# Mixing stage: head weights side by side, o in wide products whose halves DVE adds, tiles of o between halves of u

### What is the reference?

```python
V = jnp.einsum('bshd,hde->bshe', vh, Wh)          # vh: context, Wh: head weights
...
A = jnp.maximum(jnp.abs(masked.sum(axis=0)), 1.0) # one matrix for all batches
O = jnp.einsum('hst,bthe->bshe', A, V).reshape(b, s, dim)
mu = O.mean(axis=-1, keepdims=True)
var = O.var(axis=-1, keepdims=True)
Y = (O - mu) / jnp.sqrt(var + GN_EPS) * gn_gamma + gn_beta
W = jax.nn.relu(x @ wg_w)
return W * Y @ wo_w
...
x = x + jnp.tanh(g_xattn[0]) * _L0_xattn_ref(_layernorm(x, axis=-1), ctx_2048, ctx_2048, ...)
x = x + jnp.tanh(g_ffn[0]) * _L0_ffn_ref(_layernorm(x, axis=-1), ...)
```

### What was edited?

High and low head weights lie side by side, so that the high part of u meets both in one product of 256 columns; the low part of u meets the high weights in one of 128 columns. A tile of o then fills both banks of `o_ps`, as two halves that DVE copies and adds into `nrm`; statistics and norm of o read `nrm`. TensorE makes the first tile of o, half of the next u, the second tile of o, and the other half of u after z has been turned. The logits go to the first bank of the projection instead of that of the turned x, later among its products. The low part of split x reads the turned x from PSUM, and DVE's list is in another order. Renames of the weights and new semaphores are left out.

```diff
--- before.py
+++ after.py
@@ -586,6 +586,7 @@
 
         u_ps = pb("u_ps", [P, 2, DIM])
         o_ps = pb("o_ps", [P, 2, DIM])
+        o_parts = o_ps[:, :, :].rearrange("p b (h r d) -> p (b h) r d", h=2, r=2)
         t_ps = pb("t2_ps", [P, 2, DIM])
         y_ps = pb("y_ps", [P, 2, DIM])
 
@@ -689,8 +692,7 @@
             def norm_o(b):
                 act.wait_ge(o_scale, b + 1)
                 for q in range(2):
-                    wait(act, z_ready, 2 * b + q - 1)
-                    act.activation(nrm[:, q, :], o_ps[:, q, :], ACT.Identity, bias=o_rstd[:, q, 1:2],
+                    act.activation(nrm[:, q, :], nrm[:, q, :], ACT.Identity, bias=o_rstd[:, q, 1:2],
                                    scale=o_rstd[:, q, 0:1]).then_inc(n_ready, 1)
 
             def root_x(b):
@@ -759,8 +761,15 @@
                 dve.scalar_tensor_tensor(out=x1[:, q, :], in0=y_ps[:, q, :], scalar=gates[:, 2:3],
                                          in1=x_in[:, kof(b, q), q, :], op0=ALU.mult,
                                          op1=ALU.add).then_inc(x1_ready, 1)
-                dve.wait_ge(x1_ready, 2 * b + q + 1)
-                return dve.bn_stats(x_stats[:, q, :], x1[:, q, :])
+
+            def sum_o(b, q):
+
+                dve.wait_ge(o_made, 2 * b + q + 1)
+                wait(dve, z_ready, 2 * b + q - 1)
+                high = nrm[:, q, :].rearrange("p (h d) -> p h d", h=H)
+                dve.tensor_copy(high, o_parts[:, :, 0, :]).then_inc(o_copied, 1)
+                dve.wait_ge(o_copied, 2 * b + q + 1)
+                dve.tensor_tensor(high, high, o_parts[:, :, 1, :], ALU.add).then_inc(o_summed, 1)
 
             parity = [0]
 
@@ -782,30 +791,36 @@
 
                 n = links_before(b)
                 has_x, has_o = is_between(b - 2, 0, B), is_between(b, 0, B)
+                if has_x:
+                    parity[0] = k
+                    residual(b - 2, 1)
+                if has_o:
+                    sum_o(b, 0)
+                if has_x:
+                    dve.wait_ge(x1_ready, 2 * b - 2)
+                    dve.bn_stats(x_stats[:, 1, :], x1[:, 1, :]).then_inc(chain, 1)
+                    n += 1
                 if is_between(b - 3, 0, B):
                     keep_logits(b - 3)
                 if has_x:
-                    parity[0] = k
-                    residual(b - 2, 1).then_inc(chain, 1)
-                    n += 1
                     wait_alone(dve, chain, n, passed)
                     dve.bn_aggr(x_mv[:, 0, :], x_stats[:, 0, :])
                     dve.bn_aggr(x_mv[:, 1, :], x_stats[:, 1, :]).then_inc(x_var, 1)
                 if has_o:
-                    for q in range(2):
-                        dve.wait_ge(o_made, 2 * b + q + 1)
-                        ins = dve.bn_stats(o_stats[:, q, :], o_ps[:, q, :])
-                    ins.then_inc(chain, 1)
-                    n += 1
+                    sum_o(b, 1)
                 if has_x:
                     dve.wait_ge(x_root, b - 1)
                     dve.reciprocal(x_rstd[:, :, 0], x_sd[:, :]).then_inc(chain, 1)
                     n += 1
                     dve.wait_ge(chain, n)
                     shift(x_rstd, x_mv, x_scale)
-                else:
+                if has_o:
+                    for q in range(2):
+                        dve.wait_ge(o_summed, 2 * b + q + 1)
+                        ins = dve.bn_stats(o_stats[:, q, :], nrm[:, q, :])
+                    ins.then_inc(chain, 1)
+                    n += 1
                     wait_alone(dve, chain, n, passed)
-                if has_o:
                     dve.bn_aggr(o_mv[:, 0, :], o_stats[:, 0, :])
                     dve.bn_aggr(o_mv[:, 1, :], o_stats[:, 1, :]).then_inc(o_var, 1)
                     dve.wait_ge(o_root, b + 1)
@@ -820,20 +835,22 @@
                                           zt_hi[:, q, :, :].bitcast(F32), ALU.subtract).then_inc(zt_low, 1)
                 if is_between(b, 0, B - 1):
                     u_low_part(b + 1)
+                if is_between(b - 1, 0, B):
+                    parity[0] = 1 - k
+                    residual(b - 1, 0)
+                    dve.wait_ge(x1_ready, 2 * b - 1)
+                    dve.bn_stats(x_stats[:, 0, :], x1[:, 0, :])
                 if is_between(b - 2, 0, B):
                     for q in range(2):
                         dve.wait_ge(xt_high, 2 * (b - 2) + q + 1)
                         dve.scalar_tensor_tensor(out=xt_split[:, q, 1, :], in0=xt_split[:, q, 0, :].bitcast(F32),
-                                                 scalar=1.0 - SPLIT, in1=xt[:, q, :], op0=ALU.mult,
+                                                 scalar=1.0 - SPLIT, in1=t_ps[:, q, :], op0=ALU.mult,
                                                  op1=ALU.add).then_inc(xt_low, 1)
-                if is_between(b - 1, 0, B):
-                    parity[0] = 1 - k
-                    residual(b - 1, 0)
 
             def keep_logits(b):
                 dve.wait_ge(r_made, b + 1)
                 both = logits[:, 2 * b:2 * b + 2, :] if isinstance(b, int) else logits[:, bass.ds(2 * b, 2), :]
-                dve.tensor_scalar(both, t_ps[:, :, 0:E], 1.0 / SPLIT, None, ALU.mult).then_inc(r_kept, 1)
+                dve.tensor_scalar(both, y_ps[:, 0, 0:2 * E].rearrange("p (a e) -> p a e", a=2), 1.0 / SPLIT, None, ALU.mult).then_inc(r_kept, 1)
 
             def links_before(b):
 
@@ -872,48 +889,57 @@
 
         @block.tensor
         def _(pe):
-            def attend(b, k):
-
+            def attend(b, k, i):
 
                 wait(pe, c_high, b - 1)
                 pe.wait_ge(c_low, b + 1)
-                for i in range(2):
-                    wait(pe, u_low, 2 * b + i - 1)
-                    for h in (2 * i, 2 * i + 1):
-                        n = 0
-                        for kt in range(2):
-                            for c, a in ((c_hi, at_hi), (c_hi, at_lo), (c_lo, at_hi)):
-                                mm = pe.matmul(u_ps[:, i, (h % 2) * S:(h % 2 + 1) * S], c[:, k, kt, h * HD:(h + 1) * HD],
-                                               a[:, h, kt, :], start=(n == 0), stop=(n == 5))
-                                n += 1
-                    mm.then_inc(u_made, 1)
-
-            attend(0, 0)
+                wait(pe, u_low, 2 * b + i - 1)
+                for h in (2 * i, 2 * i + 1):
+                    n = 0
+                    for kt in range(2):
+                        for c, a in ((c_hi, at_hi), (c_hi, at_lo), (c_lo, at_hi)):
+                            mm = pe.matmul(u_ps[:, i, (h % 2) * S:(h % 2 + 1) * S], c[:, k, kt, h * HD:(h + 1) * HD],
+                                           a[:, h, kt, :], start=(n == 0), stop=(n == 5))
+                            n += 1
+                mm.then_inc(u_made, 1)
+
+            def output(b, q):
+
+                wait(pe, o_summed, 2 * b + q)
+                for h in range(H):
+                    both = o_ps[:, h // 2, (h % 2) * 2 * HD:(h % 2 + 1) * 2 * HD]
+                    pe.matmul(both, u_hi[:, h, q * P:(q + 1) * P], wh_pair[:, h, :, :], start=True, stop=False)
+                    mm = pe.matmul(both[:, 0:HD], u_lo[:, h, q * P:(q + 1) * P], wh_pair[:, h, 0, :], start=False,
+                                   stop=True)
+                mm.then_inc(o_made, 1)
+
+            attend(0, 0, 0)
+            attend(0, 0, 1)
 
             def step(b, k):
                 if is_between(b, 0, B):
                     pe.wait_ge(u_high, 2 * b + 2)
                     pe.wait_ge(u_low, 2 * b + 2)
-                    for q in range(2):
-                        wait(pe, n_ready, 2 * b + q - 1)
-                        for h in range(H):
-                            for n, (a, w) in enumerate(((u_hi, wh_hi), (u_hi, wh_lo), (u_lo, wh_hi))):
-                                mm = pe.matmul(o_ps[:, q, h * HD:(h + 1) * HD], a[:, h, q * P:(q + 1) * P], w[:, h, :],
-                                               start=(n == 0), stop=(n == 2))
-                        mm.then_inc(o_made, 1)
+                    output(b, 0)
+                if is_between(b, 0, B - 1):
+                    attend(b + 1, 1 - k, 0)
+                if is_between(b, 0, B):
+                    output(b, 1)
                 if is_between(b - 1, 0, B):
                     for q in range(2):
                         pe.wait_ge(z_ready, 2 * (b - 1) + q + 1)
                         wait(pe, x1_ready, 2 * (b - 2) + q + 1)
+                        if q == 0:
+                            wait(pe, r_kept, b - 2)
                         for c in range(KC):
                             mm = pe.transpose(y_ps[:, q, c * P:(c + 1) * P], z[:, 1 - k, q, c * P:(c + 1) * P], ident[:, :])
                         mm.then_inc(zt_made, 1)
                 if is_between(b, 0, B - 1):
-                    attend(b + 1, 1 - k)
+                    attend(b + 1, 1 - k, 1)
                 if is_between(b - 2, 0, B):
                     for q in range(2):
```

(20 more changed lines are left out.)

### What does the profiler show before the change?

One profiled execution on the slowest core, in us unless ns is written; L12 is line 12 of the kernel. 1 busy time (PEld: TensorE's weight loads), 2 busy tenths in 40 slices (PEclk: granted clock), 3 DMA queues, 4 the chain that ended last, 5 costly groups with the idle time before them and its releaser, 6 DMA issues.

```text
span 1092.6 us, 21090 instructions
## 1 busy us (share of the span) xinstructions
PE 1038.0 (95%) x6586; PEld 938.6 (86%) x6586; DVE 574.5 (53%) x1092; ACT 479.9 (44%) x922; POOL 576.1 (53%) x533
## 2 busy tenths in 40 slices
PE   6999999799999998899999999989999999999995
PEld 5899988799889996788999999978888888888884
DVE  6666775367777776476555555433333333333331
ACT  3343445454565554344444444334444444444442
POOL 7889882477766766107775000124554455545442
PEclk9999999899999999799999999999999999999998
DMA  9998883468667759836588999668798998865554
GB/s 352 379 328 297 297 310 104 142 221 313 237 242 252 266 218 374 316 105 193 183 273 287 332 324 328 211 185 238 192 222 223 227 207 192 191 112 99 103 100 58
DMA packets 102676, 252.21 MB, mean 231 GB/s; under 512 B 13089, under 2 KB 21921, under 8 KB 101825
## 3 DMA queue, kind: packets, MB, share of 16 engines
q1 hardware_dynamic: 65760, 160.97, 43.4%
q0 software_dynamic: 24864, 64.46, 25.1%
q10 hardware_dynamic: 11968, 25.69, 6.5%
HBM read 146.34 MB, written 104.73 MB: 230 GB/s over the span
## 4 chain that ended last, share of the span: by engine, by line
PE 52%; DVE 3%; issue 1%; ACT 1%; DMA 0%; POOL 0%; POOLq 0%; DVEq 0%; ACTq 0%
PE mm_ps L1569 17%; PE mm_ps L1494 13%; PE mm_ps L1584 10%; PE mm_ps L1506 6%; PE x_ps L1522 3%; PE h_ps L1543 2%; DVE h L1347 0%; DMA out_dram<-pair,slots 0%; ACT L1149 0%; DVE acc L1368 0%; ACT a_split L1158 0%; DVE xt L1402 0%; DVE a_split L1357 0%; DVE experts_f L1326 0%; DVE ring L1374 0%
## 5 line engine op out<-in xcount | busy, mean ns | idle before, releaser
L1569 PE MATMUL mm_ps<-ring,xt 128*128 x1136 | 196.2, 325 | 3.6 <-issue 2.3
L1569 PEld LDWEIGHTS mm_ps<-ring,xt 128*128 128x128 f32 x1136 | 187.1, 190 | 11.1 <-issue 4.8
L1494 PEld LDWEIGHTS mm_ps<-xt,ring 128*128 128x128 f32 x1408 | 183.8, 193 | 10.6 <-issue 1.9
L1494 PE MATMUL mm_ps<-xt,ring 128*128 128x256 f32 x1408 | 186.3, 285 | 1.5 <-PEq L552 0.9
L1392 DVE SCALAR_TENSOR_TENSOR h<-silu,mm_ps 128x352 f32<-128x352 f32 x71 | 37.0, 521 | 235.1 <-ACT silu L1194 235.1
L929 PE MATMUL y_ps<-ring 128*128 128x512 f32 x384 | 120.3, 426 | 2.1 <-DVE ring L819 1.3
L1584 PE MATMUL mm_ps<-ring,ht_split 128*128 (+1 forms) x426 | 117.7, 411 | 2.8 <-issue 0.5
L1471 POOL DMA_INDIRECT out_dram<-pair,slots x36 | 57.3, 1591 | 85.0 <-ACT pair L1212 52.2
L1506 PE MATMUL mm_ps<-ring,a_split 128*128 128x512 f32 x352 | 98.2, 397 | 3.5 <-DVE a_split L1357 3.5
L1584 PEld LDWEIGHTS mm_ps<-ring,ht_split 128*128 128x128 f32 (+1 forms) x426 | 76.2, 188 | 29.4 <-issue 17.9
L472 PE MATMUL w_ps<-ring 128*128 128x512 f32 x384 | 98.4, 406 | 2.8 <-ACT w_out L271 2.6
(11 more groups left out here) (188 smaller groups left out, 1909.0 us busy)
## 6 DMA issues: line engine op xcount, KB each, us to landing
ring<-expert_s SPq DMA_DIRECT2D x36, 640.0 KB, 5.5
x_in<-x_dram SPq DMA_DIRECT2D x32, 512.0 KB, 6.1
xt_s<-xt_split SPq DMA_DIRECT2D x32, 512.0 KB, 2.9
xt<-xt_s SPq DMA_DIRECT2D x32, 512.0 KB, 6.0
ring<-shared_s SPq DMA_DIRECT2D x4, 2112.0 KB, 10.0
pair<-gu_dram SPq DMA_DIRECT2D x24, 352.0 KB, 4.9
ct_in<-ctx_t_dram SPq DMA_DIRECT2D x16, 512.0 KB, 6.2
c_in<-ctx_dram SPq DMA_DIRECT2D x16, 512.0 KB, 4.3
```

The source lines that it names most:

```text
L1494: mm = pe.matmul(gu_shared(k, side), ring[:, at:at + P], xt[b % 2][:, :, p, c * P:(c + 1) * P], start=(c == 0 and p == 0), stop=(c == KC - ...
L1569: mm = pe.matmul(gu_routed(k, side), xt[k][:, 0, p, c * P:(c + 1) * P], ring[:, bass.ds(r * EXW + at, INT)], start=(c == 0 and p == 0), st ...
```

### What were the times without the change?

| | |
|---|---|
| median of 3 runs | 1098.07 us (1097.27 to 1099.77) |
| the profiled execution | 1094.37 us, its span 1092.6 us |
| PE busy, whole span | 1038.0 us (95%) |
| DVE, ACT, POOL busy, whole span | 574.5, 479.9, 576.1 us |
| PE busy from 300 to 350 us (in mixing) | 49.47 of 50 us, granted clock 1.00 |
| DVE, ACT, POOL busy in the same 50 us | 35.73, 27.44, 34.63 us |
| DVE, low part of split x, L826 (mean, 220 to 425 us) | 1667 ns |
| ACT, high part of turned z, L723 (mean, 220 to 425 us) | 576 ns |
| ACT, root of o's variance, L687 (mean, 220 to 425 us) | 280 ns |

### Did it help?

Run time went up by 4.0%.

| | before | changed |
|---|---|---|
| median (runs) | 1097.67 us (4) | 1139.51 us (4) |
| lowest to highest | 1093.31 to 1099.77 | 1136.95 to 1147.47 |
| span of the profiled execution | 1092.6 us | 1135.2 us |
| one undisturbed batch in mixing | 15.0 us | 17.0 us |

The ratio is 1.0404, with a 95% interval of 1.0374 to 1.0434: slower.

The account below looks back on a forecast made before the run. Mixing was held bound by both TensorE's work and the DVE/ACT chain ending in turned z's low part. Projection start at 9.9 us plus 7.4 makes about 17.4 us a batch, some 2.4 more; about 15 batches, 36 us: 1135 us, range 1121 to 1152.

Parts of the forecast that it names:

- TensorE's work shrinks by 0.75 us a batch: TensorE in mixing: eight wide and eight narrow products of o take 1.9 us, not 2.63; 12 us less over 16 batches.
- The projection can start at 9.9 us instead of 7.68 after the first product of o, a batch takes 17.4 us: Chain through DVE and ACT to the low part of turned z, then 7.4 us of projection; some 2.4 us more a batch.
- ACT's part: On the chain from 7.3 us: root of o 0.4, second norm of x 0.8, high part of z 0.6.
- The scale of x: DVE's chain, after the second tile's copy and addition end at 5.1 us: finishing this scale takes 0.5 us.
- the second tile was ready: TensorE in mixing: second tile of o after half of u, 0.95 + 1.5 + 0.95 us, with hand-over 3.6 us.
- About 15 batches feel it, 36 us: Mixing stage: some 2.4 us more a batch, felt by about 15 batches, 36 us in all.
- The split of x read from PSUM: DVE: some 0.7 us instead of 1.67 a tile; next batch starts on time, but the chain isn't shortened.
- The other side: Mixing: chain has unseen slack, sums hide under u, TensorE stays the bound, 12 us saved: 1086 us; faster given 0.07.

### Why was the prediction right, and where it was not?

The prediction said 1135 us, slower, and the change measured 1139.51 us (1097.67 before). The main cause is the one that it gave: DVE's copies and additions of o lie in series with the rest of DVE's and ACT's work that must end before the projection can start, and TensorE, whose work shrank, waits for it. An undisturbed batch, one that meets no load of shared weights and keeps the full clock, went from 15.0 to 17.0 us. With the products, sums and statistics of o put back as before, a batch took 14.8 us; with the additions alone left out, 15.9 us; with the lists of ACT and DVE reordered and all work kept, 16.3 us. The order of TensorE's products does not explain it: with u made whole behind both tiles of o, two batches at full clock took 16.9 and 16.7 us, the same as in the changed kernel. That path accounts for 20 us of the total in ten undisturbed batches; the other half of the loss lies at the edges of the stage and in the disturbed batches, and the total came near 1135 us in part by luck (below).

Point by point:

- *TensorE's work shrinks by 0.75 us a batch.* Right in size: in the changed kernel eight products of o, four wide and four narrow, take 0.95 us (295.87 to 296.82), twice that is 1.9 us, where 24 narrow ones took 2.63. It bought nothing, since TensorE waited 13.2 us for the norms of x and 4.7 us for the low part of the turned z in the nine batches from 280 to 430 us.
- *The projection can start at 9.9 us instead of 7.68 after the first product of o, a batch takes 17.4 us.* Right in mechanism, a little too long: 9.46 us and 17.0 us. The mis-sized term is ACT's part. The root of o's variance at 0.4, the second norm of x at 0.8 and the high part of the turned z at 0.6 were added end to end to 1.8 us; from the start of the root to the start of DVE's low part it took 1.51 us (303.07 to 304.58), as the norm and the high part each start before the one ahead has ended in the record. The step taken end to end leaves out that overlap. The scale of x, put at 0.5, took 0.27 (301.08 to 301.35). Against that the second tile was ready 0.3 us later than forecast, at 3.9 us: its first product came 1.76 us after half of u had begun (296.82 to 298.58), where 1.5 was forecast, as the sum of the first tile ended only at 298.53.
- *About 15 batches feel it, 36 us.* The ten intervals from the fourth to the fourteenth batch grew by 20.3 us (148.97 to 169.31), 2.0 each where 2.4 was forecast. All fifteen intervals grew by 31.0 us, with the two batches that meet a load of shared weights and one at a lower clock in them.
- *What the step left out: the move of the logits.* The forecast had no term for it. The logits in the projection's first bank wait for the residual of that bank, this one waits for a store, and the store was issued 4.8 us behind a load of 2.1 MB of shared weights (470.16 and 465.39 us), with two loads of 512 KB between them, and took some 10 us. That the loads hold up the store is read from this order; no run moved them. At the end of the stage TensorE stood 4.7 us and then ran at half clock; from the last low part of the turned z to the shared experts it took 25.5 us instead of 18.9. The start of the stage was not in the forecast either: it took 5.5 us longer (25.4 instead of 19.9 us to the first low part of the turned z). Of that, 4.9 us lie between the first product of the second batch's o and that low part (9.8 us, 209.29 to 219.12, against 4.9): the same sums and statistics in series, with a part of TensorE's work between them at half clock (half of u took 2.87 us instead of 1.65). Added up, 31.0 for the fifteen intervals, 6.6 for the end and 5.5 for the start, less 1.1 us by which mixing began earlier, is 42.0 of the 42.6 us between the two profiled spans. The forecast was 36 us over before and had only the batches in it, too dear by 0.4 us each; the end, the start and the disturbed batches made up for that. The mechanism was right, that the sum came out was partly luck.
- *The split of x read from PSUM takes 0.7 us instead of 1.67 and lets DVE start on time.* Right: 0.67 us, and DVE then waited for TensorE before the second residual. It doesn't shorten the path above, as was said: with the split and the logits put back a batch took 16.9 us.
- *The other side: the sums hide under u, 1086 us.* They don't. The first tile's sum hides under half of u but for 0.3 us. The second tile's does not: from its copy to the statistics it is 1.60 us in series, 0.88 with the additions left out, and the batch was then 1.1 us shorter.

How much the logits' place costs in the changed kernel itself stays open. With the logits and the split of x put back the time was the same (1139.21 us), but then DVE has 2 us more of work in a batch. It shows only where batches are short: with o put back as well, logits and split together make 17.5 us (1120.15 against 1102.61). Another 5.3 us (1102.61 against 1097.34 before) stay when o, the logits and the split are all put back, with DVE's new order and the weights side by side; these two were not parted.

### What carries over to other kernels?

When a change takes work from a full engine and gives some to another, count the new work along the path that the full engine waits for, by starts and not by busy shares: DVE had idle time in every batch and still set the length. A new place for a small result in PSUM is a new wait; ask what the reader of that bank waits for in turn, to the slowest transfer behind which it may stand. And compare batches apart by kind: reordered lists made an undisturbed batch 0.7 us shorter and the total no shorter, since two disturbed batches, which stood in waits for a store, gave it all back; the total alone would have spoken against the true cause.

### What did the runs show of the hardware?

A wait of some 4 us was paid twice on TensorE here. With o put back, TensorE stood 4.3 us and then ran at a granted clock of 0.50, the 1.2 GHz level, for 12 us in which it was busy 11.96; from 269 us on the clock was 1.00 again. Shorter waits were followed by the same in some places and not in others: with u made whole behind both tiles of o, TensorE waited 1.5 or 1.6 us once a batch, and the clock was 0.57 in the stretch behind one of these waits and stayed at 1.00 through two other batches. In the kernel before, it was 0.50 from 201 to 206 us, behind two waits of 1.5 us. This bears on a sentence of the Trainium skill, "TensorE: Matmul & The Clock Gate", section "What's actually happening": "the default state is throttled, and activity releases the throttle". The trace agrees in that the clock fell when TensorE had stood and came back while it worked; that waits of 1.6 us can be followed by half clock came as a surprise.

The split of x took 1.66 us with both inputs in SBUF and 0.67 with one of them in PSUM. The row of its line before the change (ns min, median, max), over the whole kernel and then over the last batches, where GpSimd had nothing to do:

```profile
L826 DVE SCALAR_TENSOR_TENSOR xt_split<-xt_split,xt_f x32: 684/1656/1771, 234.0 to 452.5; 128x512 fp32r<-128x512 f32 x32
...
L826 DVE SCALAR_TENSOR_TENSOR xt_split<-xt_split,xt_f x4: 684/689/693, 438.0 to 452.5; 128x512 fp32r<-128x512 f32 x4
```

So it is GpSimd beside it that makes the instruction long, and GpSimd pays too: its scaling of o took 1498 ns in the mean before and 1292 ns after, when the split no longer had both inputs in SBUF. A run shows both again: with the split and the logits put back in the changed kernel, the split took 1572 ns and GpSimd's scaling of o 1384 ns (means, 280 to 430 us). The Trainium skill, "SBUF — State Buffer", section "Who interferes with whom", states that a DVE instruction with two SBUF inputs contends with a GpSimd instruction that reads SBUF, as its second input comes through the shared read interface. The trace agrees: 1.66 us beside GpSimd, 0.69 us alone, 0.67 us with one input in PSUM.
